# Two graph networks on one core: adjacency transposed by the host, a semaphore wait one matmul later, vector statistics one operation earlier

**Trace summary.** How to read it: one execution, slowest core, us unless ns; L and a number is a source line. 1 busy time by engine, 2 the same in 40 slices (tenths; PEclk the granted TensorE clock), 3 DMA queues, 4 the chain that set the end, 5 groups by cost and what they waited for, 6 DMA issues and landing times.

```text
span 1768.5 us, 37622 instructions
## 1 busy us (share of the span) xinstructions
PE 1741.4 (98%) x11840; PEld 1714.5 (97%) x11840; DVE 1439.7 (81%) x3939; ACT 1035.1 (59%) x2190; POOL 736.4 (42%) x933
## 2 busy tenths in 40 slices
PE   7999999999999999999999999999999999999996
PEld 7999999999999999999999999999999999999996
DVE  6888888888888888888878888788878788787876
ACT  5565555556555555555665656665565656666664
POOL 4655566555566555668712221212221122211222
PEclk9999999999999999999999999999999999999998
DMA  5111111111111101121211101111011110111110
GB/s 201 43 58 30 59 48 59 42 37 51 50 56 59 42 30 59 50 96 46 77 45 60 59 18 42 58 59 59 18 55 46 59 59 24 53 42 59 59 35 19
DMA packets 73399, 93.96 MB, mean 53 GB/s; under 512 B 4640, under 2 KB 71712, under 8 KB 73376
## 3 DMA queue, kind: packets, MB, share of 16 engines
q1 hardware_dynamic: 73376, 93.68, 16.7%
HBM read 68.49 MB, written 25.17 MB: 53 GB/s over the span
## 4 chain that ended last, share of the span: by engine, by line
PE 97%; POOL 1%; DMA 1%; issue 1%; ACT 0%; DVE 0%; SPq 0%; ACTq 0%; DVEq 0%; POOLq 0%
PE n_ps_w L71 11%; PE n_ps_w L76 11%; PE n_ps_w L81 11%; PE n_ps_wh L76 8%; PE n_ps_wh L1027 8%; PE n_ps_wh L71 8%; PE n_ps_ctx L76 4%; PE n_ps_ctx L81 4%; PE n_ps_lin L76 4%; PE n_ps_lin L71 4%; PE n_ps_ctx L71 4%; PE n_ps_lin L81 4%; PE n_ps_u L356 3%; PE n_ps_u L1049 3%; PE n_ps_u L1048 3%; PE n_ps_u L1050 3%
## 5 line engine op out<-in xcount | busy, mean ns | idle before, releaser
L1223 POOL TENSOR_TENSOR n_c_sigma<-n_c_var,n_half 128x2 f32<-128x2 f32 x64 | 44.6, 697 | 578.9 <-DVE n_c_var L1324 578.9
L547 POOL TENSOR_TENSOR n_proj_lo<-n_proj,n_proj_hi 128x384 fp32r<-128x384 f32 x256 | 260.9, 1022 | 53.9 <-ACT n_proj_hi L470 53.7
L71 PE MATMUL n_ps_w<-n_w_hi,hT_halves 128*128 128x384 f32 x1152 | 272.2, 344 | 1.1 <-ACT n_ident_r L532 1.1
L76 PE MATMUL n_ps_w<-n_w_hi,hT_halves 128*128 128x384 f32 x1152 | 263.5, 336 | 0.0
L81 PE MATMUL n_ps_w<-n_w_lo,hT_halves 128*128 128x384 f32 x1152 | 262.9, 335 | 0.0
L470 ACT ACTIVATE n_proj_hi<-n_proj 128x384 fp32r<-128x384 f32 x256 | 132.8, 519 | 167.1 <-DVE n_proj L731 165.9
L76 PEld LDWEIGHTS n_ps_w<-n_w_hi,hT_halves 128*128 128x128 f32 x1152 | 206.7, 189 | 0.0
L81 PEld LDWEIGHTS n_ps_w<-n_w_lo,hT_halves 128*128 128x128 f32 x1152 | 206.3, 188 | 0.0
L731 DVE TENSOR_TENSOR n_proj<-n_ps_w,row 128x384 f32<-128x384 f32 x256 | 142.1, 555 | 69.7 <-PE n_ps_w L81 63.8
L71 PEld LDWEIGHTS n_ps_w<-n_w_hi,hT_halves 128*128 128x128 f32 x1152 | 195.2, 190 | 1.4 <-ACT n_ident_r L532 1.4
L1155 ACT ACTIVATE n_wh_hi<-n_ps_wh 128x512 fp32r<-128x512 f32 x192 | 113.6, 592 | 95.8 <-PE n_ps_wh L1027 93.6
(11 more groups left out here) (147 smaller groups left out, 4831.6 us busy)
## 6 DMA issues: line engine op xcount, KB each, us to landing
x_in<-x SPq DMA_DIRECT2D x64, 384.0 KB, 4.1
x_res<-x SPq DMA_DIRECT2D x64, 384.0 KB, 3.7
x<-x_out SPq DMA_DIRECT2D x32, 384.0 KB, 2.8
out<-x_out SPq DMA_DIRECT2D x32, 384.0 KB, 2.8
adj_in<-adj SPq DMA_DIRECT2D x64, 128.0 KB, 3.7
n_w_raw<-weights SPq DMA_DIRECT2D x9, 576.0 KB, 6.6
row<-rows SPq DMA_DIRECT2D x12, 192.0 KB, 8.0
w_raw<-weights SPq DMA_DIRECT2D x3, 576.0 KB, 8.4
```

Of the source, the lines that this page charges most:

```text
L71: pe.matmul(out, a_hi, b_hi, start=(i == 0), stop=False)
L76: pe.matmul(out, a_lo, b_hi, start=False, stop=False)
L547: pool.tensor_tensor(proj_lo[:, b, m], proj[:, b, m], proj_hi[:, b, m].bitcast(F32), ALU.subtract).then_inc(proj_lo_ready, 1)
```

**Timings so far.**

| | us |
|---|---|
| median of 3 runs | 1769.65 (1769.32 to 1769.79) |
| the profiled execution's own time | 1770.3 |
| its span | 1768.5 |
| PE busy | 1741.4 (98%) |
| DVE busy | 1439.7 (81%) |
| ACT busy | 1035.1 (59%) |
| POOL busy | 736.4 (42%) |

**Task.**

```python
h = relu(layernorm(x))
# network one, each of 2 layers
a = softmax(h @ h.T / sqrt(D)); delta = a * adj; attn = delta / (delta.sum(-1) + 1e-10)
ctx = (attn * upper) @ hl + diag(attn)[:, None] * hs + (attn * lower) @ hr   # hl, hs, hr = h @ w.T + b
h = relu(layernorm(ctx) * g + beta)
# x = x + h, then network two, each of 2 layers
u_left, u_right = h @ (h @ Wleft.T).T / sqrt(D), h @ (h @ Wright.T).T / sqrt(D)
u = u_left * triu(adj, 0) + u_right * triu(adj, 1).T
d = exp(u) * adj; ctx = (d / (d.sum(-1) + 1e-10)) @ (h @ Wlin.T + b)
h = relu(layernorm(ctx) * g + beta)
# out = x + h
```

**Change tried.** Three parts. The host hands over `adj_t`, the adjacency transposed, and the kernel loads it into `adjT`; TensorE's transposes and ScalarE's copies of it go. In network two's `context`, the wait for `lin_lo` stands ahead of the third matmul instead of the second. In network one's `step`, on VectorE, the second `x_stats_of` stands ahead of `proj_bias(it, k, 5)`.

```diff
@@ network one, vector, step
                 else:
+                    x_stats_of(it, k + 1, 1)
                     proj_bias(it, k, 5)
-                    if k in (1, 2):
-                        x_stats_of(it, k + 1, 1)
                     hT_low(it, k + 1)
@@ network two, sync
+            def load_adjT(i, s):
+                sp.dma_start(adjT[s][:], adj_t_g[bass.ds(i * STREAMS + s, 1)].rearrange("a p b d -> (a p) b d")
+                             ).then_inc(adjT_loaded[s], 16)
...
+            for s in range(STREAMS):
+                load_adjT(0, s)
...
+                sp.wait_ge(dT_ready, a_exp_masked)        # after(it, 2, 1, 1)
+                load_adjT(it + 1, 0)
                 sp.wait_ge(sum_ready, a_summed)
                 store_out(it, 0)
                 load_res(it + 1, 0)
+                sp.wait_ge(dT_ready, b_exp_masked)        # after(it, 3, 1, 1)
+                load_adjT(it + 1, 1)
                 sp.wait_ge(sum_ready, b_summed)
@@ network two, tensor
-            def transpose_adj(s):
-                for b in range(G):
-                    last = pe.transpose(ps_oT[:, ADJ + b * S:ADJ + (b + 1) * S], adj_in[s][:, b, :], ident)
-                return last
...
-                if k % STEPS < STREAMS:
-                    pe.wait_ge(adj_loaded[s], loads_until(it, group_of(k)))
-                    transpose_adj(s)
                 pe.wait_ge(o_ready, after(it, k, 1, 1))
@@ context
                 pe.wait_ge(dT_lo_ready, after(it, k, 1, 1))
+                low_high_pass(pe, ps_ctx[:, b, 0:D + 2], pairs)
                 pe.wait_ge(lin_lo_ready[b], after(it, k, 1, 1))
-                low_passes(pe, ps_ctx[:, b, 0:D + 2], pairs).then_inc(ctx_psum, 1)
+                high_low_pass(pe, ps_ctx[:, b, 0:D + 2], pairs).then_inc(ctx_psum, 1)
@@ opening of network two, tensor
-            pe.wait_ge(adj_loaded[0], 16)
-            transpose_adj(0).then_inc(oT_psum, 1)
+            pe.sem_inc(oT_psum, 1)
...
-            pe.wait_ge(adjT_ready, 1)
             transpose_o(0, 1)
@@ network two, scalar
-                    if (k + 2) % STEPS < STREAMS:
-                        copy_adjT(it, k + 2)
                     relu_hT(it, k + 2)
...
-            copy_adjT(0, 0)
...
-            copy_adjT(0, 1)
@@ network two, vector, make_sides
-                dve.wait_ge(adjT_ready, after_group(it, s, 1, 1))
+                dve.wait_ge(adj_loaded[t], loads_until(it, s))
+                dve.wait_ge(adjT_loaded[t], loads_until(it, s))
@@ arrange
+        "adj_t": np.ascontiguousarray(a["adj"].transpose(0, 2, 1)),
```

More of the change, by code:

```diff
@@ L131, in __init__ @@
         self.adj_in = [sb(f"adj_in{s}", [P, G, S]) for s in range(STREAMS)]
+        self.adjT = [sb(f"adjT{s}", [P, G, S]) for s in range(STREAMS)]
         self.ctx_o = [sb(f"ctx_o{s}", [P, G, D]) for s in range(STREAMS)]
@@ L816, in network_one, with network_two @@
         return Program(sync, tensor, scalar, gpsimd, vector, done)
-def network_two(nc, sems, shared, one, x1, adj, weights, out):
+def network_two(nc, sems, shared, one, x1, adj, adj_t, weights, out):
     iters = x1.shape[0] // (G * STREAMS)
@@ L824, in network_two @@
     x_in, x_res, x_out, adj_in = shared.x_in, shared.x_res, shared.x_out, shared.adj_in
-    ctx_o, x_o = shared.ctx_o, shared.x_o
+    ctx_o, x_o, adjT = shared.ctx_o, shared.x_o, shared.adjT
     hT_hi = [t[:, :, :, 0, :] for t in shared.hT_halves]
@@ L831, in network_two @@
     adj_g = adj.rearrange("(i b) p d -> i p b d", b=G)
+    adj_t_g = adj_t.rearrange("(i b) p d -> i p b d", b=G)
     ONE = D
@@ L853, in network_two @@
         half = sb("half", [P, G])
-        adjT = [sb(f"adjT{s}", [P, G, S]) for s in range(STREAMS)]
         sides = [sb(f"sides{s}", [P, G, 2, S]) for s in range(STREAMS)]
@@ L890, in network_two @@
         ps_oT_tiles = ps_oT[:, 0:KT * GS].rearrange("p (t b n) -> p t b n", t=KT, b=G)
-        ADJ = KT * GS
         ps_wh = ps("wh", [P, 2, 2, GS])
@@ L901, in network_two @@
         adj_loaded = [sem(f"adj_loaded{s}") for s in range(STREAMS)]
+        adjT_loaded = [sem(f"adjT_loaded{s}") for s in range(STREAMS)]
         out_stored = [sem(f"out_stored{s}") for s in range(STREAMS)]
@@ L906, in network_two @@
         hT_hi_ready, hT_lo_ready = sem("hT_hi_ready"), sem("hT_lo_ready")
-        adjT_ready, sides_done = sem("adjT_ready"), sem("sides_done")
+        sides_done = sem("sides_done")
         wh_psum, wh_hi_ready, wh_lo_ready = sem("wh_psum"), sem("wh_hi_ready"), sem("wh_lo_ready")
@@ L961, in sync @@
             with sp.Fori(0, iters - 1) as it:
-                a_normed, a_adj_used, b_normed, b_adj_used, a_summed, b_summed = (
+                a_normed, a_adj_used, b_normed, b_adj_used, a_summed, b_summed, a_exp_masked, b_exp_masked = (
                     sp.to_reg(v) for v in (
@@ L966, in sync @@
                         after(it, 1, 1, 1), after_group(it, 1, 2, 2),
-                        after_group(it, 0, G, G), after_group(it, 1, G, G)))
+                        after_group(it, 0, G, G), after_group(it, 1, G, G),
+                        after(it, 2, 1, 1), after(it, 3, 1, 1)))
                 sp.wait_ge(o_ready, a_normed)
@@ L1144, in relu_hT @@
                 act.activation(hi[:, most:], hT[:, most:], ACT.Copy).then_inc(hT_hi_ready, 1)
[L1146 to L1150, removed]
             def factor_high(it, k, ht):
@@ L1466, in network_two, with build @@
         return Program(sync, tensor, scalar, gpsimd, vector)
-def build(nc, x, adj, weights, rows, columns, consts, out):
+def build(nc, x, adj, adj_t, weights, rows, columns, consts, out):
     x1 = nc.dram_tensor("x1", x.shape, F32, kind="Internal").ap()
@@ L1473, in build @@
         one = network_one(nc, ctx, shared, x, adj, weights, rows, columns, consts, x1)
-        two = network_two(nc, ctx, shared, one, x1, adj, weights, out)
+        two = network_two(nc, ctx, shared, one, x1, adj, adj_t, weights, out)
         block = ctx.enter_context(nc.Block())
```

**After the run.**

| | before | after |
|---|---|---|
| median, us | 1769.32 | 1749.79 (1749.16 to 1750.65) |
| profiled execution's own time | 1770.3 | 1749.79 |
| its span | 1768.5 | 1748.0 |
| PE busy | 1741.4 | 1721.0 |
| DVE busy | 1439.7 | 1435.3 |

The account below looks back on a forecast made before the run. TensorE was taken to bound both networks. Terms of 7.0 us (adjacency), 7.5 us (context) and 6.4 us (network one's statistics) summed to 20.9 us off 1769.65, giving 1748.8 us, range 1744.5 to 1755.5.

Parts of the forecast that it names:

- That TensorE bounds both networks: Both networks: TensorE is 97% of the chain that ended last, so only a shorter matmul stream or closed small gaps save time.
- Network one's statistics, 6.4 us: Network one, VectorE before the last bias: statistics in idle time bring hT's low half 0.4 us earlier; 0.20 us in 32 steps.
- The context's wait, 7.5 us: Network two's context, image two's second matmul: waiting for the linear output's low half costs 9.3 us over 16 iterations; 7.5 counted.
- The transposed adjacency, 7.0 us: Network two: adjacency arrives by DMA, TensorE saves 0.22 us of transposes in each of 32 groups; loads should stay hidden.
- ScalarE's copy of 0.39 us: Network two, ScalarE's copy of the transposed adjacency: it goes too, with no gain of its own in the sum.
- The strongest way to the other side: Network two: adjacency loads land late before VectorE's masks, 0.8 us per 32 groups more than all gains, 1775 us; slower 0.03.

**Why the prediction came out right, and which of its sizes did not.**

The kernel went from 1769.32 to 1749.79 us. **The main cause is that TensorE, which bounds both networks, lost idle gaps and two transposes a group: 0.44 us in each iteration of network one and 0.80 us in each of network two, sixteen of each.** Taken alone, the later wait in the context gave 9.6 us, the earlier statistics 7.5 us and the transposed adjacency 3.3 us. The prediction was 1748.8 us, by terms of 7.5, 6.4 and 7.0 us for these three. The time and all three directions came out. That it is only 1.0 us off is luck: two terms were too small, by 2.1 and 1.1 us, the third was too large by 3.7, or 4.4 on top of the others, and these errors cancelled.

An iteration of network two has four steps, numbered from 0, each with one group of two images in one layer. Each step has a context block, six matmuls on TensorE, three for each image; undisturbed it takes 1.06 us. The transposes of the adjacency stood in the steps 2 and 3.

**That TensorE bounds both networks.** Right: it is busy 98% of the span before and after, and what its stream loses the kernel gains. With the wait moved alone the four context blocks lost 0.59 us and the iteration 0.60 (54.80 to 54.20). A pair of transposes put back as idle work, into a place that nobody reads, lengthened step 2 by 0.22 us.

**Network one's statistics, 6.4 us.** The prediction put 0.55 us of VectorE work into an idle time of 0.68 us ahead of the last bias, so that the low half of hT, an operand of the scores, would no longer hold them. Alone this made the kernel 7.5 us faster (1761.99 against 1769.46 us). The mechanism was right: the low half now ends 0.31 us ahead of the scores' weight load, which waits for nothing. The size read from the gap, 0.20 us in two of four steps, was a little small; the iteration lost 0.44 us and not 0.40, which is 7.0 us in sixteen.

**The context's wait, 7.5 us.** The prediction counted 9.3 us of waiting and kept back 1.8 us in case the third matmul's weight load would still hang on the low half of the linear output. It does not: with this part alone every context block is at its undisturbed 1.06 us and the kernel 9.6 us faster (1759.91 us). The first count was the right one. The prediction read a start at 0.33 us in most steps; it is two of four (0.33 and 0.31 us, one has 0.25 and one no wait), but the count took each step's own excess.

**The transposed adjacency, 7.0 us. This is the step that failed.** The prediction multiplied 0.22 us of transposes by 32 groups, as if TensorE kept all of it, and of what TensorE meets next said only that the loads would stay hidden. They do, landing in 2.5 us. But alone this part gave 3.3 us (1766.12 us). On top of the other two it gave about 2.6 us, an estimate, as no run has those two without it: 1769.46 less the 9.55 and 7.47 us that they gave alone is 1752.44. Half of the groups paid in full or nearly so, in step 2: 0.19 us with this part alone, 0.21 (13.66 to 13.45) where the wait had been moved too. In step 3, where the other half's transposes stood, most of the 0.22 us was given back: alone the part shortened this step by 0.04 us, and within the whole change by 0.09.

The reason is an operation of VectorE ahead of step 3's context. There it adds the two masked sides of the scores, with both inputs in SBUF, while GpSimd runs the residual's two additions of the layer norm's shift. The addition does not finish before GpSimd does: 0.42 us in the other steps, it takes 0.82 in this one before the change and 1.04 after, and ends 0.28 us behind GpSimd in both. GpSimd's work does not hang on the transposes: it starts 8.37 us behind the end of the preceding context block before the change and 8.35 after. So TensorE's earlier scores only lengthen the addition. The low half of dT, an operand of the context's second matmul, comes no earlier, and TensorE, now 0.2 us earlier, waits for it.

Two runs show it from both sides. With the transposes kept as idle work the addition is back at 0.81 us and the context block of step 3 goes from 1.18 to 1.06 us. With GpSimd's shift operations of network two left out the addition takes 0.42 us and the block is 1.06 us too. The Trainium skill, on the page SBUF — State Buffer, section Who interferes with whom, says that a VectorE instruction with two SBUF inputs contends with a GpSimd instruction that reads SBUF, and that the ports they share are an exclusive lock. The trace agrees: VectorE's mask, which takes one input from PSUM, has its 0.69 us in every step, also beside GpSimd, and only the addition is stretched.

The rest of what this part lost on top of the other two lies mainly in step 1. VectorE's low half of dT starts 0.1 us later there whenever the adjacency is loaded, with or without the transposes, and the context block is 1.14 us instead of the 1.06 that the moved wait alone gave. Sixteen times 0.08 us is 1.3 us. That it comes from the loading queue waiting on VectorE's semaphore was tried and is out: with another semaphore the kernel takes 1750.47 us and the start is unchanged. The cause is open; the program's new layout and the new places of the tiles were not tested by themselves. Step 0 is 0.03 us longer (13.43 to 13.45) in every run without the transposes, which no run explains either; sixteen times that is about 0.4 us.

**ScalarE's copy of 0.39 us.** The prediction gave it nothing. Right: with the copy gone and the transposes kept, network two's steps 0, 2 and 3 are as long as with the copy still there (13.43, 13.67 and 13.66 us against 13.43, 13.66 and 13.66 with only the wait moved), and no step is shorter.

**The strongest way to the other side**, that loads would land late before the masks, did not happen: the mask operation has its 0.69 us and starts 0.2 us behind the start of the next linear part in all four steps, before and after.

**What to carry to other kernels.**

Where an engine has no idle time, a piece taken off it is worth its pitch on the timeline only if the operand that it meets next can come earlier too. Here that operand hung on GpSimd's work, which did not move. Follow the chain behind the piece for one step, and look for an operation that is longer in this step than in its siblings. Take each part of a change alone: here the total was 1.0 us off and one part by more than half, which only the runs of single parts showed. An idle engine just ahead of an operation that waits is the place for work that does not wait, as the statistics of network one were worth 7.5 us without any being saved.

**What the runs showed of the hardware that was not expected.**

- A VectorE operation held up by GpSimd shows no idle time in the profile; it is longer. The addition of 128 x 256 with both inputs in SBUF took 0.42, 0.81 or 1.04 us, and where it was long its end lay 0.28 to 0.29 us behind GpSimd's, in all seven kernels whose GpSimd makes the shift operations.
- The same holds in network one of the kernel before. VectorE's product of two SBUF tiles of 128 x 128 with its sums (delta) takes 0.28 us in the median where GpSimd is idle at its start (48 times), and 0.69 us where it starts inside a GpSimd operation (80 times). The same operation with one input from PSUM (the diagonal) takes 0.28 to 0.29 us in both cases.
- A matmul that starts late behind its weight load costs more than its wait: the next one follows at 0.25 to 0.28 us instead of 0.18. In a step 1 before the change the second image's second matmul started at 1235.40 instead of 0.18 us after 1235.07, a wait of 0.15 us, and the third at 1235.65; this context block was 0.24 us longer (1.30 against 1.06).
- A transpose of 128 x 128 takes 0.27 us in the record, and two of them in the stream cost TensorE 0.22 us together: the kernel pays the pitch and not the duration. The Trainium skill, on the page TensorE: Matmul & The Clock Gate, Part 4, has about 275 ns for one of 128 x 128 in a kernel, beside a figure for bf16; the record of this fp32 one agrees with 272 ns.
